# Padding ahead of each expert's rows, last tiles that end with the last row, and a tile table on partitions

## The chip, the cores and the metric

One core of one Trainium2 chip runs the whole program. The metric is the time of one execution on the device in microseconds (us); the profiled execution has a time of its own.

## What is computed

The reference is a sequence of two layers with layer norms. The part that the change touches is the mixture of experts at the end of the second layer, over 4096 tokens of 256 channels, 8 experts with 1024 hidden units each:

```python
def _moe_mlp(x, gate_w, gate_b, w1, w2):
    xf = x.reshape(b * n, d)
    logits = xf @ gate_w + gate_b
    one_hot = jax.nn.one_hot(jnp.argmax(logits, axis=-1), E, dtype=xf.dtype)
    h = jax.nn.gelu(jnp.einsum('td,edh->teh', xf, w1), approximate=True)
    y = jnp.einsum('teh,ehd->ted', h, w2)
    return jnp.einsum('te,ted->td', one_hot, y)
x = x + _msa(_layernorm(x, ln1_w, ln1_b), w_qkv, w_proj)
x = x + _moe_mlp(_layernorm(x, ln2_w, ln2_b), gate_w, gate_b, w1, w2)
x = _layernorm(x + ..., axis=-1)
```

Each token goes through the one expert that its gate scores highest, so a kernel may sort tokens by expert and run each expert on its own tokens.

## The kernel before

Five stages follow each other, each a block of five engine programs with a barrier behind it: wave sampling, projection, attention, `project_and_route`, `experts`. The last two matter here.

`project_and_route` takes the attention's result (Y) in nine chunks (seven of four 128-token tiles, two of two). TensorE turns a chunk (L1922), projects it (L1931), turns the normalised rows (L1941), makes gate scores (L1964) and counts tokens per expert (L1952 to L1955). VectorE adds, takes statistics, finds each token's expert, and gives each token a slot: a row in the scratch tensor `routed`, in which every expert has a region of 4096 + 128 rows. POOL scatters the rows of a chunk to their slots, one indirect DMA per tile (L1733), 32 in all. A routed row holds the normalised token, the residual sum and the token's number. SP loads the chunks of Y and of the residual y0 (L1668, L1671). `next_` counts the next free row of each region; at the end it stands behind each expert's last row.

Then the pads: 128 rows of zeros, with token numbers beyond 4095 (`padrow`), are written behind each expert's last row, so that a tile of 128 rows that begins in the expert's rows never holds anything else. `next_` is cast to whole numbers (`pad`, L1887), SP loads four of these into registers and issues four pads (L1674 to L1677), ACT does the other four (L1789, L1790). Meanwhile VectorE makes the table of tiles (L1895 to L1909): there are always 39 tiles (4096/128 + 7, enough for any routing), and for each the table has its expert (`expert`) and its first row in `routed` (`at`), both as 39 numbers on partition 0. Tiles beyond the last expert's rows begin at the last expert's pads. SP waits for the table, loads the first w1 (L1680), waits for all scatters and pads, and loads the first row tile (L1686).

`experts` runs over the 39 tiles. SP loads 128 rows of `routed` (L2008, eight buffers) and the expert's w1 of 1 MB (L2014, three buffers), with addresses from registers loaded from the table. VectorE turns the rows (L2080), ACT normalises (L2058), TensorE makes the hidden layer (`widen`, L2120, 32 matmuls), ACT the gelu (L2065), TensorE the output (`narrow`, L2130, 16 matmuls, after `widen` of the next tile). VectorE adds the residual and takes statistics, POOL turns the variance (L2038) into a factor (L2040), VectorE normalises (`ex_out`, L2101, four buffers), and POOL scatters the rows to their tokens in `out` (L2043); rows with a token number beyond 4095 are dropped. Before L2038 of tile j POOL waits until the scatter of tile j - 2 has landed.

Of the kernel before, what the change touches and what calls it, by code (L numbers as in the profile page):

```python
# [55 lines left out]
def build(nc, io, dr):  # L56

    with ExitStack() as top:
# [42 lines left out]
        expert, at = sb(top, "expert", [1, MT], I32), sb(top, "tile_row", [1, MT], I32)  # L101
# [1501 lines left out]
def project_and_route(nc, sem, sb, ps, io, dr, ident, weights, w_in, expert, at, first_in, first_loaded, y_out, first_rows, rows_in, w1, w1_in):  # L1603
# [22 lines left out]
    padrow, pad = sb("pg_padrow", [P, ROW]), sb("pg_pad", [1, E], I32)  # L1626
    tiles, start, hop = sb("pg_tiles", [1, E]), sb("pg_start", [1, E]), sb("pg_hop", [1, E])
    below, earlier = sb("pg_below", [1, E, E]), sb("pg_earlier", [1, E, E])
    js, begun, hops = sb("pg_js", [1, MT]), sb("pg_begun", [1, MT, E]), sb("pg_hops", [1, MT, E])
    exf, atf, js128 = (sb("pg_" + n, [1, MT]) for n in ("exf", "atf", "js128"))  # L1630
# [5 lines left out]
    summed, numbered, hotd, counted, placed, padded, route, table = (sem("pg_" + n) for n in (  # L1636
        "summed", "numbered", "hot", "counted", "placed", "padded", "route", "table"))
    sent = [sem(f"pg_sent{i}") for i in range(RING)]
    pads_sent = [sem(f"pg_pads_sent{i}") for i in range(2)]
# [5 lines left out]
    ROUTE, PLACES, CONSTS, TABLE = 5, 4, 13, 14  # L1645
# [14 lines left out]
    with nc.Block() as block, nc.allow_non_contiguous_dma(reason="per-channel vectors"):  # L1660
        @block.sync
        def _(sp):
            for i in range(1, CHUNKS):
                sp.wait_ge(turned, i)
                if FIRST[i] == (B - 1) * BT:
                    for s, n in y_out:
                        sp.wait_ge(s, n)
                sp.dma_start(yc[:, 0:SIZES[i], :], tokens(dr["Y"], i)).then_inc(y_in, 16)  # L1668
                if i >= 2:
                    sp.wait_ge(summed, i - 1)  # L1670
                sp.dma_start(y0[i % 2][:, 0:SIZES[i], :], tokens(dr["y0"], i)).then_inc(y0_in[i % 2], 16)  # L1671
# [9 lines left out]
            row = sp.value_load(at[0:1, 0:1], min_val=0, max_val=E * REGION - P)  # L1681
            for i in range(CHUNKS - RING, CHUNKS):
                sp.wait_ge(sent[i % RING], sends(i))
            for u in range(2):
                sp.wait_ge(pads_sent[u], E // 2 * 16)
# [3 lines left out]
        def _(pool):  # L1689
# [21 lines left out]
            count(js128[:], [[P, MT]])  # L1711
# [31 lines left out]
        def _(a):  # L1743
# [41 lines left out]

            a.wait_ge(consts, CONSTS)
            a.wait_ge(padded, 1)
            for e in range(1, E, 2):
                row = a.value_load(pad[0:1, e:e + 1], min_val=0, max_val=E * REGION - P)  # L1789
                a.dma_start(dr["routed"][bass.ds(row, P), :], padrow[:]).then_inc(pads_sent[1], 16)  # L1790

        @block.vector
        def _(dve):
# [93 lines left out]
            v.tensor_copy(pad[:], next_[0:1, :]).then_inc(padded, 1)  # L1887

            def each_tile(a):
                return a[:].unsqueeze(1).to_broadcast([1, MT, E])  # L1890

            def for_experts(a):
                return a[:].unsqueeze(2).to_broadcast([1, MT, E])

            c.link(v.scalar_tensor_tensor(out=tiles[:], in0=next_[0:1, :], scalar=P / 2 - 0.5, in1=region[0:1, :], op0=ALU.add, op1=ALU.subtract))  # L1895
            c.link(v.tensor_scalar(tiles[:], tiles[:], 1.0 / P, MAGIC, ALU.mult, ALU.add))
            c.did(v.memset(hop[:], 0.0))
            c.link(v.scalar_tensor_tensor(out=earlier[:], in0=tiles[:].unsqueeze(1).to_broadcast([1, E, E]), scalar=MAGIC, in1=below[:],
                                          op0=ALU.subtract, op1=ALU.mult))
            c.did(v.tensor_scalar(hop[:, 1:E], tiles[:, 0:E - 1], MAGIC, -float(P), ALU.subtract, ALU.mult))  # L1900
            c.link(v.reduce_sum(start[:], earlier[:], AX.X))
            c.did(v.tensor_scalar(hop[:, 1:E], hop[:, 1:E], float(REGION), None, ALU.add))
            c.link(v.tensor_tensor(begun[:], for_experts(js), each_tile(start), ALU.is_ge))
            c.link(v.tensor_tensor(hops[:], begun[:], each_tile(hop), ALU.mult))
            c.did(v.reduce_sum(exf[:], begun[:], AX.X))
            c.link(v.reduce_sum(atf[:], hops[:], AX.X))
            c.link(v.tensor_tensor(atf[:], atf[:], js128[:], ALU.add))
            c.did(v.tensor_scalar(expert[:], exf[:], 1.0, None, ALU.subtract))
            c.link(v.tensor_scalar(at[:], atf[:], next_[0:1, E - 1:E], None, ALU.min))  # L1909
            assert c.n == TABLE  # L1910
# [71 lines left out]
def experts(nc, sem, sb, ps, io, dr, ident, w2, weights, expert, at, row, row_in, w1, w1_in):  # L1982
# [17 lines left out]
    with nc.Block() as block:  # L2000
        @block.sync
        def _(sp):
            def load_row(j):
                r = sp.value_load(at[0:1, j:j + 1], min_val=0, max_val=E * REGION - P)
# [5 lines left out]
            def load_w1(j):  # L2010
                e = sp.value_load(expert[0:1, j:j + 1], min_val=0, max_val=E - 1)
# [15 lines left out]
        def _(pool):  # L2027
# [4 lines left out]
            for j in range(MT):  # L2032
                if j >= 2:
                    pool.wait_ge(sent[j % 2], j // 2 * 16)
# [7 lines left out]
                pool.wait_ge(outd, j + 1)  # L2042
                pool.indirect_dma_start(out=out, out_offset=bass.IndirectOffsetOnAxis(ap=row[j % ROWS][:, 2 * C:2 * C + 1].bitcast(I32), axis=0),  # L2043
# [131 lines left out]
```

## Time and profile before

| what | us |
|---|---|
| runs: median (lowest, highest of 3) | 1713.1 (1712.34, 3198.98) |
| profiled execution, its time | 1711.22 |
| profiled execution, its span | 1709.5 |
| TensorE busy in the span | 1559.5 |
| VectorE busy in the span | 1337.7 |
| stage `project_and_route`, about | 1326 to 1417 |
| stage `experts`, about | 1417 to 1709.5 |

Times in the rows are microseconds from the span's start unless marked ns. A row of the chain of waits tells what the program's end was waiting for at that time; a row of the timeline tells what an engine did and, in brackets, how long it had been idle and what ended that. PE is TensorE, PEld its weight loads, DVE VectorE, ACT ScalarE, POOL GpSimd, SP SyncE; a q behind a name means the engine's queue (its sequencer). The granted clock (PEclk) is a share of TensorE's full 2.4 GHz. The highest of the three runs was a disturbed one.

### The profile page before, as it was taken

The numbers are of one execution on the slowest core, as the hardware profiler recorded it, in microseconds if no ns is written. First come the engines' busy times: TensorE is split into PE (matmuls) and PEld (weight loads), VectorE is DVE, ScalarE is ACT, GpSimd is POOL, SyncE is SP. The second block draws the span as 40 slices with busy tenths as digits, with TensorE's granted clock in tenths as the row PEclk, the third lists the DMA queues.
The fourth block names the chain that finished last, engine by engine and source line by source line (L and its number), as shares of the span: only waits on it lengthen the run. The fifth ranks groups of instructions, "written<-read, shape, count | busy, mean of one in ns | idle before, by whom it ended". The sixth has DMA issues, their size and how long they took to land. (4 is left out here: it accounts for less than half of the span.)

```text
span 1709.5 us, 32696 instructions
## 1 busy us (share of the span) xinstructions
PE 1559.5 (91%) x10146; PEld 855.3 (50%) x10146; DVE 1337.7 (78%) x2953; ACT 1017.5 (60%) x1739; POOL 200.1 (12%) x369
## 2 busy tenths in 40 slices
PE   6579999978998999999999999999998877999997
PEld 5466566545554223223323232333222766999997
DVE  4889999835677888888888888988883575777773
ACT  3399999924444777777677777767777442222221
POOL 1211121122110000000000000000000261222222
PEclk9789999989999999999999999999999988999999
DMA  3300110014865422222212221222111567565551
GB/s 104 87 1 20 42 48 20 13 56 148 245 206 202 94 69 51 53 67 68 63 49 64 69 65 43 62 69 68 52 31 44 157 238 267 198 204 205 204 206 54
DMA packets 159152, 171.32 MB, mean 100 GB/s; under 512 B 73102, under 2 KB 119183, under 8 KB 158992
## 3 DMA queue, kind: packets, MB, share of 16 engines
q1 hardware_dynamic: 153008, 155.54, 30.3%
q0 software_dynamic: 4432, 12.66, 1.9%
q8 instruction: 62, 1.02, 0.3%
q10 hardware_dynamic: 1552, 1.30, 0.2%
q14 instruction: 98, 0.80, 0.2%
HBM read 120.73 MB, written 49.23 MB: 99 GB/s over the span
## 5 line engine op out<-in xcount | busy, mean ns | idle before, releaser
L1442 ACT ACTIVATE at_p<-at_pst 128x512 f32<-128x512 f32 x1024 | 539.8, 601 | 218.6 <-PE at_pst L1540 210.0
L1455 DVE TENSOR_REDUCE at_mx<-at_pmx 128x1 f32<-128x512 f32 x980 | 620.0, 681 | 62.0 <-PE at_pmx L1521 61.0
L1521 PE MATMUL at_pmx<-at_k,at_q 96*128 96x512 bf16 x980 | 375.2, 383 | 1.3 <-DVE at_mx L1455 1.2
L1540 PE MATMUL at_pst<-at_q,at_k 99*128 99x512 bf16 x1024 | 351.7, 381 | 14.8 <-ACT at_p L1442 11.5
L1550 PE MATMUL at_pacc<-at_p,at_v 128*32 128x512 f32 x2048 | 272.7, 604 | 0.9 <-ACT at_p L1442 0.7
L1521 PEld LDWEIGHTS at_pmx<-at_k,at_q 96*128 96x128 bf16 x980 | 95.0, 97 | 238.6 <-DVE at_mx L1455 176.6
L491 ACT ACTIVATE ws_A<-ws_steps,par_beta,par_alpha 128x672 f32<-128x672 bf16 (+2 forms) x256 | 200.1, 855 | 4.5 <-issue 3.9
L603 DVE TENSOR_TENSOR ws_AT<-ws_pA,ws_hitT 128x768 f32<-128x768 f32 (+1 forms) x192 | 180.3, 950 | 20.2 <-PE ws_pA L733 19.1
L1540 PEld LDWEIGHTS at_pst<-at_q,at_k 99*128 99x128 bf16 x1024 | 99.2, 98 | 160.4 <-ACT at_p L1442 97.9
L733 PE MATMUL ws_pA<-ident,ws_A 128*128 128x128 f32 x1088 | 151.1, 285 | 25.9 <-ACT ws_A L491 23.5
L733 PEld LDWEIGHTS ws_pA<-ident,ws_A 128*128 128x128 f32 x1088 | 121.0, 145 | 85.6 <-ACT ws_A L491 40.9
L2065 ACT ACTIVATE ex_hT<-ex_pH 128x1024 f32<-128x1024 f32 x39 | 39.9, 1024 | 202.4 <-PE ex_pH L2120 202.4
L2080 DVE STREAM_TRANSPOSE ex_zr<-ex_row 32x64 f32<-32x64 f32 x608 | 143.2, 236 | 20.7 <-DMA ex_row<-scratch_routed 12.8
L2120 PE MATMUL ex_pH<-ex_zT,ex_w 128*128 128x128 f32 x1248 | 147.7, 277 | 2.9 <-ACT ex_zT L2058 2.9
L2120 PEld LDWEIGHTS ex_pH<-ex_zT,ex_w 128*128 128x128 f32 x1248 | 147.2, 194 | 5.4 <-issue 3.4
L2130 PE MATMUL ex_pY<-w,ex_hT 128*128 x624 | 141.2, 379 | 0.7 <-DVE ex_x L2090 0.7
L2130 PEld LDWEIGHTS ex_pY<-w,ex_hT 128*128 128x128 f32 x624 | 115.6, 190 | 15.2 <-issue 1.1
L1696 POOL MEMSET pg_eps<- 128x1 f32 x1 | 0.1, 104 | 799.2 <-POOLq L1328 799.2
L1550 PEld LDWEIGHTS at_pacc<-at_p,at_v 128*32 128x32 f32 x2048 | 40.8, 108 | 93.6 <-ACT at_p L1442 58.5
L755 PE MATMUL ws_acc<-ws_AT,ws_x 128*32 128x384 f32 (+3 forms) x768 | 77.4, 479 | 0.0
L1199 PE MATMUL gp_pQ<-gp_zT,gp_wqkv 128*128 128x512 f32 x128 | 61.7, 608 | 0.0
L1018 ACT ACTIVATE gp_split<-gp_rest 128x512 bf16<-128x512 f32 x32 | 20.1, 630 | 62.3 <-DVE gp_rest L1062 62.3
(249 smaller groups left out, 1490.9 us busy)
## 6 DMA issues: line engine op xcount, KB each, us to landing
ex_w<-in_L_ffn_w SPq DMA_DIRECT2D x39, 1024.0 KB, 5.2
at_q<-scratch_qs SPq DMA_DIRECT2D x192, 64.0 KB, 2.7
at_k<-scratch_ks SPq DMA_DIRECT2D x192, 64.0 KB, 2.7
ex_row<-scratch_routed SPq DMA_DIRECT2D x39, 258.0 KB, 5.0
scratch_v<-gp_v SPq DMA_DIRECT2D x8, 1024.0 KB, 7.8
at_v<-scratch_v SPq DMA_DIRECT2D x32, 256.0 KB, 3.3
w<-in_L_ffn_w SPq DMA_DIRECT2D x16, 512.0 KB, 4.2
scratch_qs<-gp_split SPq DMA_DIRECT2D x16, 384.0 KB, 3.1
```

What stands on the lines that cost most here:

```text
L491: nc.scalar.activation(A[:, h % QUAD, cols(g, r)], KB[g][:, cols(g, r)], ACT.Exp, bias=par["beta"][:, t, h], scale=par["alpha"][:, t, h]). ...
L603: v.tensor_tensor(AT[h // QUAD][:, home(h, m[0]):home(h, m[-1]) + 1, :].rearrange("p s l -> p (s l)"), p[:, 0:len(m) * P], mask, ALU.mult) ...
L733: last = nc.tensor.transpose(p[:, to], a, ident[:])
L755: last = nc.tensor.matmul(acc[hq][h4 * WD:(h4 + 1) * WD, rs[0] * P:(rs[-1] + 1) * P], xb[at][:, j, h * WD:(h + 1) * WD], AT[hq][:, home(h, ...
L1442: a.activation(pt[k // 2 % 4][:, k % 2, :], pst[bank(k)][:], ACT.Exp).then_inc(exped, 1)
L1455: v.reduce_max(mx[u % 2][:, m // 2, m % 2:m % 2 + 1], pmx[bank(m)][:], AX.X).then_inc(red, 1)
L1521: nc.tensor.matmul(pmx[bank(m)][:], qst[u][0:ROWS, h, nt * P:(nt + 1) * P], kst[u][0:ROWS, h, kh * HALF:(kh + 1) * HALF], start=True, stop ...
L1540: nc.tensor.matmul(pst[bank(k)][:], kst[u][:, h, t * P:(t + 1) * P], qst[u][:, h, p * HALF:(p + 1) * HALF], start=True, stop=True).then_in ...
L1550: last = nc.tensor.matmul(pacc[at:at + 2 * DK, :], vst[u][:, s, h, :], pt[(2 * s + p) % 4][:, h, :], start=(s == 0), stop=(s == BT - 1))
L2080: last = v.transpose(zr[j % 2][c * Q:(c + 1) * Q, :, q * Q:(q + 1) * Q], z[q * Q:(q + 1) * Q, :, c * Q:(c + 1) * Q])
L2120: last = nc.tensor.matmul(pH[:, c, :], w1[j % WBUFS][:, k, c * P:(c + 1) * P], zT[:, k, :], start=(k == 0), stop=(k == KC - 1))
L2130: last = nc.tensor.matmul(pY[:], hT[j % 2][:, c, :], w2[:, c, bass.ds(e, 1), :], start=(c == 0), stop=(c == HC - 1))
```

## The change

Three things.

1. The pads go ahead of each expert's rows: the first 128 rows of each region are pad rows, the expert's rows follow. Their place doesn't depend on the routing, so SP writes all eight in the loop over chunks, between the loads of chunks 1 and 2, with fixed addresses; ACT writes none.
2. An expert's last tile ends with its last row. It may begin in the rows of the tile before it (which are then computed and written twice, with the same result) or in the pads. Tiles beyond the last expert's rows repeat its last tile. As two scatters can now write the same token, each scatter waits until the one before it has landed; the wait stands right ahead of the scatter, and that ahead of L2038 goes.
3. The table is computed with a tile on each of 39 partitions, 8 experts along each, instead of 39 x 8 on one partition; `expert` and `at` are read from partition j.

```diff
             for i in range(1, CHUNKS):
+                if i == 2:
+                    sp.wait_ge(consts, CONSTS)
+                    for e in range(E):
+                        sp.dma_start(dr["routed"][e * REGION:e * REGION + P, :], padrow[:]).then_inc(pads_sent, 16)
                 sp.wait_ge(turned, i)
...
-            sp.wait_ge(consts, CONSTS)
-            sp.wait_ge(padded, 1)
-            for e in range(0, E, 2):
-                row = sp.value_load(pad[0:1, e:e + 1], min_val=0, max_val=E * REGION - P)
-                sp.dma_start(dr["routed"][bass.ds(row, P), :], padrow[:]).then_inc(pads_sent[0], 16)
             sp.wait_ge(table, TABLE)
-            e = sp.value_load(expert[0:1, 0:1], min_val=0, max_val=E - 1)
+            e = sp.value_load(expert[0:1, :], min_val=0, max_val=E - 1)
...
-            count(next_[:], [[REGION, E]])
-            count(region[:], [[REGION, E]])
-            count(js[:], [[1, MT]])
+            count(next_[:], [[REGION, E]], base=P)
+            count(region[:], [[REGION, E]], base=P)
+            count(js[:], [[0, 1]], channel=1)
...
-            a.wait_ge(consts, CONSTS)
-            a.wait_ge(padded, 1)
-            for e in range(1, E, 2):
-                row = a.value_load(pad[0:1, e:e + 1], min_val=0, max_val=E * REGION - P)
-                a.dma_start(dr["routed"][bass.ds(row, P), :], padrow[:]).then_inc(pads_sent[1], 16)
...
-            v.tensor_copy(pad[:], next_[0:1, :]).then_inc(padded, 1)
...
-            c.link(v.tensor_tensor(begun[:], for_experts(js), each_tile(start), ALU.is_ge))
+            c.link(v.tensor_scalar(begun[:], start[:], js[:], None, ALU.is_le))
...
+            c.link(v.reduce_sum(lastf[:], gaps[:], AX.X))
+            v.tensor_scalar(expert[:], exf[:], 1.0, None, ALU.subtract).then_inc(table, 1)
+            v.scalar_tensor_tensor(out=at[:], in0=atf[:], scalar=js128[:], in1=lastf[:], op0=ALU.add, op1=ALU.min).then_inc(table, 1)
...
-                r = sp.value_load(at[0:1, j:j + 1], min_val=0, max_val=E * REGION - P)
+                r = sp.value_load(at[j:j + 1, :], min_val=0, max_val=E * REGION - P)
...
-                if j >= 2:
-                    pool.wait_ge(sent[j % 2], j // 2 * 16)
                 pool.wait_ge(aggred, j + 1)
...
                 pool.wait_ge(outd, j + 1)
+                if j:
+                    pool.wait_ge(sent[(j - 1) % 2], (j + 1) // 2 * 16)
                 pool.indirect_dma_start(out=out, ...
```

SP's queue at the end of `project_and_route` before: behind the last chunk load (`first_y<-scratch_y`) stand four times a register load of `pg_pad`, three instructions on registers and a pad (the first of the four is shown), and behind those the loads of the first w1 and the first row tile.

```order
L1671 DMA first_y<-scratch_y 128x2x256 [waits pg_summed]
L1676 TENSOR_LOAD pg_pad [waits pg_padded,pg_consts]
L1676 ISA x2
L1677 ISA
L1677 DMA scratch_routed<-pg_padrow 128x516
```

And after, at the beginning of the stage (line numbers are the changed kernel's): the loads of chunk 1 (Y, y0), the pads, the loads of chunk 2.

```order
L1672 DMA first_y<-scratch_Y 128x4x256 [waits pg_turned]
L1675 DMA pg_y<-scratch_y 128x4x256
L1667 DMA scratch_routed<-pg_padrow 128x516 [waits pg_consts]
L1667 DMA scratch_routed<-pg_padrow 128x516 x7
L1672 DMA first_y<-scratch_Y 128x4x256 [waits pg_turned]
L1675 DMA first_y<-scratch_y 128x4x256 [waits pg_summed]
```

The pads moved from behind all chunk loads to between those of chunk 1 and chunk 2, and lost their register loads and the wait for `pg_padded`.

VectorE's table before, from the last slot on:

```order
L1826 CAST pg_slot<-pg_slotf 128x2
L1887 CAST pg_pad<-pg_next 1x8
L1895 SCALAR_TENSOR_TENSOR pg_tiles<-pg_next,pg_region 1x8
...
L1903 TENSOR_TENSOR pg_begun<-pg_js,pg_start 1x312
L1904 TENSOR_TENSOR pg_hops<-pg_begun,pg_hop 1x312
L1905 TENSOR_REDUCE pg_exf<-pg_begun 1x39
L1906 TENSOR_REDUCE pg_atf<-pg_hops 1x39
L1907 TENSOR_TENSOR pg_atf<-pg_atf,pg_js 1x39
L1908 TENSOR_SCALAR expert<-pg_exf 1x39
L1909 TENSOR_SCALAR tile_row<-pg_atf,pg_next 1x39
```

And after:

```order
L1818 CAST pg_slot<-pg_slotf 128x2
L1880 SCALAR_TENSOR_TENSOR pg_tiles<-pg_next,pg_region 39x8
...
L1890 TENSOR_SCALAR pg_begun<-pg_start,pg_js 39x8
L1891 TENSOR_TENSOR pg_hops<-pg_begun,pg_hop 39x8
L1892 TENSOR_TENSOR pg_gaps<-pg_begun,pg_ends 39x8
L1893 TENSOR_REDUCE pg_exf<-pg_begun 39x1
L1894 TENSOR_REDUCE pg_atf<-pg_hops 39x1
L1895 TENSOR_REDUCE pg_lastf<-pg_gaps 39x1
L1896 TENSOR_SCALAR expert<-pg_exf 39x1
L1897 SCALAR_TENSOR_TENSOR tile_row<-pg_atf,pg_js,pg_lastf 39x1
```

The cast to `pg_pad` is gone, the four long operations have 8 elements on a partition instead of 312, and the operations for an expert's end (`pg_ends`, not shown, `pg_gaps`, `pg_lastf`) are new.

POOL in `experts` before, tiles 1 to 3 (`ex_out` tells that the rows are ready, `ex_sent0` and `ex_sent1` that a scatter has landed):

```order
L2043 DMA out<-ex_out,ex_row 4096x256 [waits ex_out]
L2038 TENSOR_TENSOR ex_ve<-ex_mv,ex_eps 128x1 [waits ex_out,ex_aggr,ex_sent0]
L2040 TENSOR_TENSOR ex_rs<-ex_ve,ex_power 128x1 [waits ex_rstd]
L2043 DMA out<-ex_out,ex_row 4096x256 [waits ex_out]
L2038 TENSOR_TENSOR ex_ve<-ex_mv,ex_eps 128x1 [waits ex_out,ex_aggr,ex_sent1]
```

And after:

```order
L2031 DMA out<-ex_out,ex_row 4096x256 [waits ex_sent0,ex_out]
L2024 TENSOR_TENSOR ex_ve<-ex_mv,ex_eps 128x1 [waits ex_out,ex_aggr]
L2026 TENSOR_TENSOR ex_rs<-ex_ve,ex_power 128x1 [waits ex_rstd]
L2031 DMA out<-ex_out,ex_row 4096x256 [waits ex_sent1,ex_out]
L2024 TENSOR_TENSOR ex_ve<-ex_mv,ex_eps 128x1 [waits ex_out,ex_aggr]
```

The wait for a landing moved from the variance, where it was for the scatter two tiles back, to the scatter, where it is for the one just before.

## Rows read from the trace of the kernel before

**Rows 1.** The page, its first line.

```profile
span 1709.5 us, 32696 instructions
```

**Rows 2.** Chain of waits in the expert stage: start us, us, engine and line.

```profile
1435.86 3.57 PE ex_pH L2120 x32
1439.43 3.46 PE ex_pY L2130 x16
```

**Rows 3.** Chain of waits between the two stages.

```profile
1411.23 5.05 DMA scratch_routed<-pg_padrow
...
1416.56 2.70 DMA ex_row<-scratch_routed
...
1420.98 5.71 PE ex_pH L2120 x32
```

**Rows 4.** Timeline between the stages: start us, us, engine, line, operation.

```profile
1404.96 0.17 DVE L1826 CAST pg_slot<-pg_slotf 128x2 int32<-128x2 f32 x1
1405.17 0.16 DVE L1887 CAST pg_pad<-pg_next 1x8 int32<-1x8 f32 x1
1405.25 0.15 DVE L1895 SCALAR_TENSOR_TENSOR pg_tiles<-pg_next,pg_region 1x8 f32<-1x8 f32 x1
...
1406.66 4.90 SPq L1677 DMA_DIRECT2D scratch_routed<-pg_padrow  x4
1406.67 0.96 POOL L1733 DMA_INDIRECT scratch_routed<-pg_rows,pg_slot  x1 [0.30 <-issue]
1406.78 0.47 DVE L1904 TENSOR_TENSOR pg_hops<-pg_begun,pg_hop 1x312 f32<-1x312 f32 x1
...
1412.91 0.42 SPq L1680 DMA_DIRECT2D ex_w<-in_L_ffn_w  x1
...
1420.32 1.44 SPq L2008 DMA_DIRECT2D ex_row<-scratch_routed  x2
```

**Rows 5.** DMA issues of three stretches: KB each, median us from issue to landing.

```profile
ex_w<-in_L_ffn_w SPq DMA_DIRECT2D x33, 1024.0 KB, 5.2
ex_row<-scratch_routed SPq DMA_DIRECT2D x32, 258.0 KB, 5.0
...
scratch_routed<-pg_rows,pg_slot POOLq DMA_INDIRECT x7, 3.1
...
scratch_routed<-pg_rows,pg_slot POOLq DMA_INDIRECT x32, 4.5
```

**Rows 6.** Routing stage's start: timeline, an issue's landing, stretches (PE, PEld, DVE, ACT, POOL, clock, DMA).

```profile
1337.67 0.37 SPq L1668 DMA_DIRECT2D first_y<-scratch_Y  x1
...
first_y<-scratch_Y SPq DMA_DIRECT2D x1, 512.0 KB, 3.7
...
1342.30 1.04 PE L1922 MATMUL pg_pY<-ident,first_y 128*128 128x128 f32 x8
...
1344.10 0.99 ACT L1750 COPY pg_yT<-pg_pY 128x1024 f32<-128x1024 f32 x1
...
1334.00:1337.00 3.00, 3.00 (x12) 2.43 (x11) 0.14 (x1) 0.00 (x0) 0.00 (x0) 0.64 0.00 0
...
1407.00:1414.00 7.00, 0.00 (x0) 0.00 (x0) 1.60 (x6) 0.00 (x0) 0.63 (x1) 0.50 1.00 366
```

**Rows 7.** Scatters L2043: landings of 33 full tiles, of the last five; timeline of one.

```profile
DMA to landing us min/median/max: 5.6/5.8/6.6
...
out<-ex_out,ex_row POOLq DMA_INDIRECT x5, 2.2
...
1564.55 0.41 DVE L2101 TENSOR_SCALAR ex_out<-ex_x,ex_mv,ex_rs 128x256 f32<-128x256 f32 x1 [1.01 <-POOL ex_rs L2040]
...
1565.77 1.04 POOL L2043 DMA_INDIRECT out<-ex_out,ex_row  x1 [1.25 <-DVE ex_out L2101]
...
1570.71 0.18 POOL L2038 TENSOR_TENSOR ex_ve<-ex_mv,ex_eps 128x1 f32<-128x1 f32 x1 [3.91 <-issue]
```

**Rows 8.** The pause as a stretch: PE, PEld, DVE, ACT, POOL busy, granted clock, DMA share, GB/s.

```profile
1405.00:1419.00 14.00, 0.00 (x0) 0.00 (x0) 3.38 (x16) 0.00 (x0) 2.05 (x4) 0.50 0.87 302
```

More of the change, by code:

```diff
@@ L1625, in project_and_route @@
     slot = sb("pg_slot", [P, TILES], I32)
[L1626 to L1630, printed above, removed]
+    padrow = sb("pg_padrow", [P, ROW])
+    tiles, start, hop, ends = (sb("pg_" + n, [MT, E]) for n in ("tiles", "start", "hop", "ends"))
+    below, earlier = sb("pg_below", [MT, E, E]), sb("pg_earlier", [MT, E, E])
+    begun, hops, gaps = (sb("pg_" + n, [MT, E]) for n in ("begun", "hops", "gaps"))
+    js, js128, exf, atf, lastf = (sb("pg_" + n, [MT, 1]) for n in ("js", "js128", "exf", "atf", "lastf"))
     x2 = [sb(f"pg_x2{i}", [P, T, C]) for i in range(2)]
@@ L1635, in project_and_route @@
     pC = ps("pg_pC", [P, T + 1, E])
-    summed, numbered, hotd, counted, placed, padded, route, table = (sem("pg_" + n) for n in (
-        "summed", "numbered", "hot", "counted", "placed", "padded", "route", "table"))
+    summed, numbered, hotd, counted, placed, route, table = (sem("pg_" + n) for n in (
+        "summed", "numbered", "hot", "counted", "placed", "route", "table"))
     sent = [sem(f"pg_sent{i}") for i in range(RING)]
-    pads_sent = [sem(f"pg_pads_sent{i}") for i in range(2)]
+    pads_sent = sem("pg_pads_sent")
     MAGIC = 1.5 * 2.0 ** 23
@@ L1644, in project_and_route @@
         "turned", "yT", "projected", "added", "stats", "waited", "aggr", "root", "rstd", "n2", "n2T", "zT", "gate"))
[L1645 removed]
+    ROUTE, PLACES, CONSTS, TABLE = 5, 4, 13, 17
     WAITS = 16 * len(weights)
@@ L1886, in _ @@
             dve.wait_ge(placed, CHUNKS)
-            v.tensor_copy(pad[:], next_[0:1, :]).then_inc(padded, 1)
[L1889 to L1895, printed above, removed]
+            last = next_[0:MT, :]
+            c.link(v.scalar_tensor_tensor(out=tiles[:], in0=last, scalar=P / 2 - 0.5, in1=region[0:MT, :], op0=ALU.add, op1=ALU.subtract))
@@ L1896, in _ @@
             c.link(v.tensor_scalar(tiles[:], tiles[:], 1.0 / P, MAGIC, ALU.mult, ALU.add))
             c.did(v.memset(hop[:], 0.0))
-            c.link(v.scalar_tensor_tensor(out=earlier[:], in0=tiles[:].unsqueeze(1).to_broadcast([1, E, E]), scalar=MAGIC, in1=below[:],
+            c.did(v.tensor_scalar(ends[:, 0:1], last[:, 0:1], -float(P), None, ALU.add))
+            c.link(v.scalar_tensor_tensor(out=earlier[:], in0=tiles[:].unsqueeze(1).to_broadcast([MT, E, E]), scalar=MAGIC, in1=below[:],
@@ L1899, in _ @@
                                           op0=ALU.subtract, op1=ALU.mult))
             c.did(v.tensor_scalar(hop[:, 1:E], tiles[:, 0:E - 1], MAGIC, -float(P), ALU.subtract, ALU.mult))
+            c.did(v.tensor_tensor(ends[:, 1:E], last[:, 1:E], last[:, 0:E - 1], ALU.subtract))
             c.link(v.reduce_sum(start[:], earlier[:], AX.X))
             c.did(v.tensor_scalar(hop[:, 1:E], hop[:, 1:E], float(REGION), None, ALU.add))
-            c.link(v.tensor_tensor(begun[:], for_experts(js), each_tile(start), ALU.is_ge))
@@ L1904, in _ @@
-            c.link(v.tensor_tensor(hops[:], begun[:], each_tile(hop), ALU.mult))
+            c.link(v.tensor_scalar(begun[:], start[:], js[:], None, ALU.is_le))
+            c.did(v.tensor_tensor(hops[:], begun[:], hop[:], ALU.mult))
+            c.link(v.tensor_tensor(gaps[:], begun[:], ends[:], ALU.mult))
             c.did(v.reduce_sum(exf[:], begun[:], AX.X))
-            c.link(v.reduce_sum(atf[:], hops[:], AX.X))
-            c.link(v.tensor_tensor(atf[:], atf[:], js128[:], ALU.add))
-            c.did(v.tensor_scalar(expert[:], exf[:], 1.0, None, ALU.subtract))
@@ L2010, in load_w1 @@
             def load_w1(j):
-                e = sp.value_load(expert[0:1, j:j + 1], min_val=0, max_val=E - 1)
+                e = sp.value_load(expert[j:j + 1, :], min_val=0, max_val=E - 1)
                 if j >= WBUFS:
@@ L2124, in narrow @@
             def narrow(j):
-                e = pe.value_load(expert[0:1, j:j + 1], min_val=0, max_val=E - 1)
+                e = pe.value_load(expert[j:j + 1, :], min_val=0, max_val=E - 1)
                 pe.wait_ge(gelu, j + 1)
```

13 lines of the change are left out of this document (6 added, 7 removed).

## The prediction

> **What bounds the kernel now.** I read four views, in this order. First the page: a span of 1709.5 us [rows 1]. Then the chain of waits in the expert stage: from 1435.9 us on it is TensorE alone, 3.57 us of L2120 and 3.46 us of L2130 in turn, so a tile takes 7.03 us and nothing else is on the path until the last tile [rows 2]. 39 tiles run whatever the routing says, before and after, so this stage keeps its length unless a tile is made to wait. Third, the chain between the two stages: pads are issued one after another, the last of them (1411.23) takes 5.05 us to land, only then does SP issue the first row tile (1416.56, landing after 2.70 us), and with a turn and a normalisation behind it TensorE starts tile 0 at 1420.98 [rows 3]. TensorE does nothing from 1405 to 1419 [rows 8]. That gap is what the change can touch. Fourth, the timeline of the gap [rows 4] and of the two other places that are touched: the start of the routing stage [rows 6] and the scatters of the result [rows 7].
>
> **Pads away from the gap.** Before, SP and ACT each load four addresses and issue four pads, SP's last at 1411.23 [rows 3]; only then does SP load the expert number, and the first weights (w1) leave at 1412.91 [rows 4]. After, SP goes from the table straight to w1. I rebuild its times.
>
> The table. A VectorE operation that waits for the one before starts 0.21 us after it (1404.96, 1405.17), one that doesn't 0.08 us after it (1405.17, 1405.25) [rows 4]. Two operations of 312 elements and two sums over 312 cost about 0.47 us each before [rows 4]; after, they run on 39 partitions with 8 elements each, and I price them like the other small operations of these rows (0.15 to 0.17 us). The cast to pad goes; two operations for the ends, one product and one sum come in. From 1405.17 on that is 8 dependent steps at 0.21 and 8 independent ones at 0.08, 2.3 us: the table is ready at 1407.5.
>
> Wait to issue. The pad cast ended at 1405.33 and SP's first pad left at 1406.66 [rows 4]: 1.33 us for wake-up, register load and address. So w1 leaves at 1407.5 + 1.33 = 1408.8 instead of 1412.91. The first row's address is loaded 1.10 us behind it (two row loads start 1.10 us apart, since both and the space between take 1.44 us and one takes 0.34 [rows 4]): 1409.9. It still waits for the last scatter into routed, started at 1406.67 [rows 4] and not moved. Scatters without other traffic land in 3.1 us [rows 5], this one at 1409.8. So no wait is felt.
>
> Landing. In the expert stage a row load that follows its w1 lands in 5.0 us, w1 in 5.2 [rows 5]. So w1 lands at 1414.0 and the row at 1409.9 + 5.0 = 1414.9, where it landed at 1416.56 + 2.70 = 1419.26. Gain **4.3 us** (4.36 rounded down). Bounds: were the row as quick as the 2.70 us of now [rows 3], it would be there at 1412.6, and tile 0 would start 1.72 us behind it (1420.98 less 1419.26), at 1414.3: a gain of 6.6. Were the last scatter to take 4.5 us, the median of all 32 [rows 5], the row would leave at 1411.5 and land at 1416.5: a gain of 2.8. I take 4.3, as w1 with a row behind it is what the expert stage repeats. ACT's four pads run beside SP's and end no later, so they give nothing more.
>
> The clock. Tile 0's L2120 took 5.71 us [rows 3] where later ones take 3.57 [rows 2]: TensorE's granted clock stood at 0.50 (1.2 GHz) in the pause ahead of it [rows 8]. The pause after the change is still some 10 us, 1405 to 1415, so I leave these 2.1 us in. Bounds: 3.57 at full clock, 7.1 at half, so 2.1 less or 1.4 more.
>
> **Pads at the start.** Eight issues without a register load, at about 0.4 us each (an issue takes 0.37 [rows 6]), stand on SP behind the loads of chunk 1. They wait for POOL's constants, and SP's next item, chunk 2's load, isn't issued before 1337.67, when its buffer is free [rows 6]: SP's 3.2 us are hidden. The transfers: eight pads are 2.1 MB; between 1407 and 1414, when these same eight were moving, the engines were full and gave 366 GB/s [rows 6], so 0.72 us each, 5.8 us together. From 1334 to 1337 nothing moved [rows 6]. If the pads start at 1333.6, behind chunk 1, they end at 1339.4. Chunk 2's load took 3.7 us, to 1341.4 [rows 6]; its transfer would start some 0.5 us late. It has room: TensorE turns the chunk at 1342.30 for 1.04 us, and ACT fetches it only at 1344.10 [rows 6], behind four normalisations of its own. So 0.9 us ahead of the turn and 0.76 us behind it are free. Cost **0**. Bounds: 0, and if a pad took 1.2 us the load would land 3.8 us late, 2.1 us beyond its room.
>
> The Trainium skill (DMA: Bandwidth & Descriptors, Queues, rings and completion order) says that a DMA engine takes descriptors in ring order. By that rule chunk 2's load stands behind all eight pads; the rule speaks against this edit, and the sum by it is that of rival A, below, if pads are slow, and that of this paragraph if they are not.
>
> **Scatters of the result.** Each tile's scatter (L2043) now waits until the one before has landed. Queued behind it on POOL is the next tile's variance (L2038), for which VectorE waits. A scatter lands 5.6 to 6.6 us after its start, median 5.8 [rows 7], and starts are 7.03 us apart. POOL needs 0.81 us from the end of its wait to the start (ex_out ends at 1564.96, the scatter starts at 1565.77 [rows 7]). 5.8 + 0.81 = 6.6 is under 7.03, so the ordinary tile meets its wait; the slowest makes the next scatter 0.4 us late, and POOL is idle 3.91 us ahead of L2038 [rows 7], which takes that in. Cost 0 while this cover holds.
>
> At the end it shows. All 39 tiles now write real rows, where the last five scatters, quick to land at 2.2 us [rows 7], carried few. No load runs beside them, as the last w1 is loaded for tile 38 while tile 36 is at work. Bounds for a last scatter of 128 rows of 1 KB: 2.2 us, and 5.8 as in the crowded tiles; the nearest row is a scatter of 128 rows of 2 KB without traffic, 3.1 us [rows 5]. Half the bytes put it at 2.6: **0.4 us** later. At 5.8 it would be 3.6 later.
>
> The Trainium skill (DMA: Bandwidth & Descriptors, Anatomy of one DMA — SWDGE (gpsimd) path) fits a GpSimd DMA as 2.0 us plus bytes over 436 GB/s. For 128 KB that is an estimate of 2.3 us, a cost of 0.1 here and a sum lower by 0.3; the 5.8 us of the crowded tiles disagree with it.
>
> A register load from partition j instead of partition 0 is the same instruction with another address; I price it at 0, as SP and TensorE's sequencer run ahead within the 7.03 us.
>
> **Sum.** -4.3 + 0 + 0.4 = -3.9 us against the profiled execution's 1711.2 us (its span and 1.7 around it): 1707.3. The runs' median of 1713.1 is 1.9 above that execution, so 1709.2 as a median.
>
> **Rivals.**
> - A, 0.12: the early pads eat half the gain. They take 1.2 us each, chunk 2 is 2.1 late: -1.8, 1711.3. For it: the chunk loads stand behind them on one queue. Against: 1.7 us of room.
> - B, 0.06, slower: the scatters become the bound. From a landing of 6.2 us on (6.2 + 0.81 = 7.03) the cycle of scatters is longer than a tile. At 6.6 us in every tile it is 7.41: 33 crowded tiles cost 12.5 us less the 3.9 of cover, 8.6, and the sum is +4.7, 1717.8. For it: the median has only 0.4 us of margin. Against: half of the scatters are under 5.8 us [rows 7], and few rows are added. Over 2% (34 us) it comes only from a landing of 7.5 us.
> - C, 0.10: the clock or the first row goes to its good end: -6.0 to -6.2, about 1707.
> - D, 0.06: the last scatter takes 5.8 us, as those of full tiles do beside w1's megabyte: the tail costs 3.6 and not 0.4, the sum is -0.7, 1712.4, and the change doesn't show. For it: no scatter of 128 result rows has landed faster than 5.6 so far [rows 7]. Against: nothing else moves by then.
>
> **How the numbers follow.** The forecast, 1707.5 to 1711, has 0.66. The range runs from 1705.5 to 1713: it takes in A, C and D, the bounds 2.8 and 6.6 of the gap and either bound of the clock by itself, and leaves out B. About 2% is what a measurement of this kernel can tell from no change. Only B can reach that, at a landing that no scatter here had: faster 0.01, within 0.96, slower 0.03.
>
> **What would show it.** Right: w1's first issue 3.7 us behind the last slot (1405.1 here), the first row's landing near 1415, tile 0 near 1416.6; chunk 2's turn within 0.8 us of its place; scatters 7.03 us apart; the last one landing 2.5 to 3 us after its start. Wrong: a first row that leaves late for the last scatter, or lands later than 1416.5; TensorE idle behind chunk 2's turn; TensorE idle among the tiles; scatter starts that drift away from ex_out.

## The result, and the profile after

The change took 0.2% off: a median of 1709.95 us against 1713.47 us of the kernel before, measured beside it; the ratio is 0.9978, with a 95% interval of 0.9969 to 0.9987. That is the same by the bound of 2%. The profiled execution took 1707.73 us. Its span, from the page's first line, is 3.5 us shorter than that of [rows 1]:

```profile
span 1706.0 us, 32690 instructions
```

Measured from the end of the last slot (L1818, before L1826), the 3.54 us split as follows.

| stretch | before | after | change |
|---|---|---|---|
| up to the routing stage's first turn | 1327.79 | 1327.65 | -0.14 |
| from there to the end of the last slot | 77.34 | 77.43 | +0.09 |
| last slot to tile 0's first hidden matmul | 15.85 | 12.08 | -3.77 |
| tile 0 to the start of the last scatter | 282.72 | 282.66 | -0.06 |
| last scatter's start to the end | 5.81 | 6.15 | +0.34 |

The whole gain is in the gap between the stages. Its chain of waits (start us, us, what), which answers to [rows 3]:

```profile
1406.62 2.85 DMA scratch_routed<-pg_rows,pg_slot
...
1409.79 5.65 DMA ex_row<-scratch_routed
...
1415.48 0.70 PE ex_pZ L2098 x2
...
1416.21 0.81 ACT ex_zT L2046 x2
...
1417.16 5.70 PE ex_pH L2108 x32
```

No pad is in it any more. The last scatter into `routed` lands at 1409.47, the first row leaves 0.3 us later and takes 5.65 us. Tile 0's L2108 still takes 5.70 us. The timeline of the same stretch (start us, us, engine, line, operation), against [rows 4]:

```profile
1404.91 0.17 DVE L1818 CAST pg_slot<-pg_slotf 128x2 int32<-128x2 f32 x1
...
1406.29 0.21 DVE L1890 TENSOR_SCALAR pg_begun<-pg_start,pg_js 39x8 f32<-39x8 f32 x1
...
1407.24 0.20 DVE L1897 SCALAR_TENSOR_TENSOR tile_row<-pg_atf,pg_js,pg_lastf 39x1 int32<-39x1 f32 x1
1408.47 0.40 SPq L1679 DMA_DIRECT2D ex_w<-in_L_ffn_w  x1
1409.79 0.35 SPq L1684 DMA_DIRECT2D ex_row<-scratch_routed  x1
```

The table is done 2.37 us behind the last slot instead of 3.58, as its operations on 39 partitions take 0.2 us and not 0.47. How long w1 and the first row took to land stands in the rows of the DMA issues (KB, us to landing), against [rows 5]:

```profile
ex_w<-in_L_ffn_w SPq DMA_DIRECT2D x1, 1024.0 KB, 6.3
...
ex_row<-scratch_routed SPq DMA_DIRECT2D x1, 258.0 KB, 5.6
```

TensorE's pause stays at the lower level of its clock, as in [rows 8] (PE, PEld, DVE, ACT, POOL busy, granted clock, DMA share, GB/s):

```profile
1405.00:1416.00 11.00, 0.52 (x2) 0.29 (x2) 2.16 (x18) 0.00 (x0) 2.04 (x4) 0.50 0.74 250
```

Where the pads are now, at the start of the routing stage, the timeline against [rows 6]:

```profile
1330.09 6.03 SPq L1667 DMA_DIRECT2D scratch_routed<-pg_padrow  x8
...
1337.39 0.39 SPq L1672 DMA_DIRECT2D first_y<-scratch_Y  x1
...
1342.76 1.09 PE L1910 MATMUL pg_pY<-ident,first_y 128*128 128x128 f32 x8 [0.58 <-DMA first_y<-scratch_Y]
...
1343.89 1.01 ACT L1748 COPY pg_yT<-pg_pY 128x1024 f32<-128x1024 f32 x1
```

The eight issues keep SP for 6.03 us, 0.75 us each; single ones took up to 1.6 us. SP is free 1.3 us before chunk 2's load can leave. That load takes 5.3 us where it took 3.7, and TensorE waits 0.58 us for it. ACT fetches the turned chunk directly behind its own normalisations, so nothing of this reaches the stage's end in this execution.

And the scatters of the result (L2031), against [rows 7]: who waited for one, how long they took to land, and the issues of the last two.

```profile
  POOL out L2031: 3.1, 2
...
DMA to landing us min/median/max: 2.5/6.0/6.6
...
out<-ex_out,ex_row POOLq DMA_INDIRECT x2, 2.5
```

POOL's idle time ahead of two scatters ended with a landing, 3.1 us together. The wait itself is the smaller part of that: the slowest scatter came 1.28 us behind the end of its `ex_out`, where 0.81 us is usual. The chain of waits from 1432 to 1690 is made of TensorE's two lines alone, as before, so neither wait reached it.

### The profile page after: what moved, and what is told of

The parts are those of the page before. It is cut to its first block and busy times, and to the rows that moved or that the text cites. A ratio compares the mean times of both kernels' runs of the same rounds, so it can differ in the third digit from the quotient of the medians.

```text
span 1706.0 us, 32690 instructions
## 1 busy us (share of the span) xinstructions
PE 1558.9 (91%) x10146; PEld 855.2 (50%) x10146; DVE 1336.7 (78%) x2955; ACT 1017.0 (60%) x1739; POOL 200.2 (12%) x369
## 5 line engine op out<-in xcount | busy, mean ns | idle before, releaser
L2108 PE MATMUL ex_pH<-ex_zT,ex_w 128*128 128x128 f32 x1248 | 147.7, 277 | 2.9 <-ACT ex_zT L2046 2.9
L2108 PEld LDWEIGHTS ex_pH<-ex_zT,ex_w 128*128 128x128 f32 x1248 | 147.2, 194 | 5.4 <-issue 3.4
L755 PE MATMUL ws_acc<-ws_AT,ws_x 128*32 128x384 f32 (+3 forms) x768 | 77.4, 479 | 0.0
```

What stands on the lines that cost most here:

```text
L755: last = nc.tensor.matmul(acc[hq][h4 * WD:(h4 + 1) * WD, rs[0] * P:(rs[-1] + 1) * P], xb[at][:, j, h * WD:(h + 1) * WD], AT[hq][:, home(h, ...
L2108: last = nc.tensor.matmul(pH[:, c, :], w1[j % WBUFS][:, k, c * P:(c + 1) * P], zT[:, k, :], start=(k == 0), stop=(k == KC - 1))
```

## The experiments

Each is the changed kernel with one edit, where nothing else is said. Gap is the time from the end of the last slot to tile 0's first hidden matmul; "to the end" is from the last slot to the start of the last scatter. Ratios are to the kernel before, timed beside each.

| kernel | median us | ratio, interval | gap | to the end |
|---|---|---|---|---|
| before (profiled execution) | | | 15.85 | 298.57 |
| after | 1709.95 | 0.9978, 0.9969 to 0.9987 | 12.08 | 294.74 |
| after, run again | 1709.79 | 0.9974, 0.9962 to 0.9986 | 11.31 | 296.22 |
| pads in the gap | 1713.74 | 0.9995, 0.9982 to 1.0008 | 15.65 | 298.33 |
| before, with the new table's shape | 1715.28 | 1.0006, 0.9991 to 1.0020 | 16.61 | 298.86 |
| table on one partition | 1709.63 | 0.9975, 0.9963 to 0.9988 | 12.84 | 295.25 |
| pads twice | 1718.84 | 1.0028, 1.0015 to 1.0041 | 11.13 | 296.11 |
| before, with the new wait | 1714.66 | 0.9998, 0.9982 to 1.0014 | 16.59 | 301.86 |
| first w1 on ACT's queue | 1711.58 | 0.9988, 0.9975 to 1.0001 | 12.16 | 294.44 |
| row ahead of w1 | 1713.01 | 0.9988, 0.9972 to 1.0003 | 11.96 | 296.59 |
| row ahead, both addresses first | 1710.92 | 0.9976, 0.9961 to 0.9990 | 10.71 | 295.63 |
| that, w1 in halves | 1709.85 | 0.9974, 0.9960 to 0.9988 | 9.79 | 292.20 |
| that, pause filled | 1709.36 | 0.9975, 0.9962 to 0.9987 | 9.83 | 292.37 |
| that, second row early | 1706.93 | 0.9958, 0.9941 to 0.9975 | 10.88 | 291.85 |

**Pads back in the gap, without register loads.** What did the pads cost there, the loading of their addresses or the writing?

```diff
+            sp.wait_ge(placed, CHUNKS)
+            for e in range(0, E, 2):
+                sp.dma_start(dr["routed"][e * REGION:e * REGION + P, :], padrow[:]).then_inc(pads_sent[0], 16)
             sp.wait_ge(table, TABLE)
```

ACT writes the other four, and the early ones are gone.

> The changed kernel with its pads (fixed addresses, ahead of the rows) put back behind the last placed slot: four on SP, four on ACT. The gap is counted from the end of the last slot to the start of tile 0: 15.85 us in the kernel before, 12.08 in the changed one. My theory: of the 3.8 us, the register loads and the serial issue were the larger part, the pads' transfers the smaller. Pads leave from 1405.5 to 1407.2, are moved by about 1413, the row leaves at 1413.5 and lands at 1416.4: gap 13.0 us, span 1 us above the changed kernel's. Rival: the transfers and landings of eight pads are the price whatever the issue costs, and the gap is back at 15.5 to 16 us.

The timeline and then the chain of waits of that kernel:

```profile
1407.28 3.10 SPq L1675 DMA_DIRECT2D scratch_routed<-pg_padrow  x4
```

```profile
1409.26 8.95 DMA scratch_routed<-pg_padrow
...
1418.42 2.75 DMA ex_row<-scratch_routed
```

SP was through with its pads at 1410.4, and ACT's last one left 2.0 us behind the last slot. It landed 10.96 us behind the slot all the same, where the last pad of the kernel before landed 11.15 behind it. The gap was 15.65 and not 13.0. So the theory that the register loads were the price fell: the rest is the writing of 2.1 MB in this place, beside the last scatters and w1. It holds up even what doesn't wait for it: the first w1, which waits for no pad, took 8.41 us and landed 13.26 us behind the slot, where it landed 9.68 behind it with the pads early.

**The new table's shape in the kernel before.** The table is computed on 39 partitions, pads and scatters stay as they were.

> The kernel before with one edit: its table of tiles on 39 partitions, pads where they were. My theory: the table is done about 1.2 to 1.4 us sooner, but SP is at its pads until 1411.6 and doesn't look at it before: gap 15.85 us, no gain. Rival: the shorter table gives its 1.2 us by itself.

The table was ready 2.31 us behind the last slot, 1.3 earlier, and w1 left 7.78 us behind it as before, since SP stood at its pads. The gap was 16.61, 0.76 more than in the kernel before, as the last pad landed 0.6 us later behind the slot (11.73 us). Nothing is gained, as foretold. In the chain of waits the last pad still holds the row:

```profile
1412.32 5.66 DMA scratch_routed<-pg_padrow
```

**The table on one partition in the changed kernel.** The reverse: pads early, the table as long operations on partition 0.

```diff
-    begun, hops, gaps = (sb("pg_" + n, [MT, E]) for n in ("begun", "hops", "gaps"))
+    begun, hops, gaps = (sb("pg_" + n, [1, MT, E]) for n in ("begun", "hops", "gaps"))
```

> The changed kernel with its table of tiles on one partition, as before the change (39 x 8 numbers along it, and one product and one sum more than before). My theory: the first weights wait for the table one for one. The table is done 2.0 us later (1409.5 instead of 1407.4), w1 and the row leave 2 us later, the gap is 14.0 us instead of 12.1. Rival: the row waits for the last scatter's landing (1409.5) and w1 has room, so the gap grows by less than 0.7 us.

The table came 1.98 us later and w1 left 1.98 us later, but tile 0 began only 0.76 us later: w1 and the row then landed faster.

```profile
ex_w<-in_L_ffn_w SPq DMA_DIRECT2D x1, 1024.0 KB, 5.1
...
ex_row<-scratch_routed SPq DMA_DIRECT2D x1, 258.0 KB, 4.4
```

That is between the two theories. By these two traces about 0.8 of the 3.8 us belong to the table once the pads are away, the other 3 to the pads; between the medians (1709.63 and 1709.95) nothing of it is to be seen. Run again, the changed kernel itself had a gap of 11.31, so two executions of one kernel differ here by as much as the table is worth, and its share (0.8 us by the one, 1.5 by the other) stays open.

**Pads twice.** Eight more pads, to an unused tensor, behind the eight: where does the cover at the stage's start end?

```diff
+                    for e in range(E):
+                        sp.dma_start(dr["spare"][e * P:(e + 1) * P, :], padrow[:]).then_inc(pads_sent, 16)
```

> The changed kernel with twice the pads at the early place: eight more of the same size go to an unused scratch tensor, right behind the eight. My theory: the early place is free only as far as its room goes (chunk 2's load landed at 1342.7 in the changed kernel, its turn ended 0.04 us before ScalarE came for it, so the room is used up). The load leaves at about 1342.4 and lands at 1348, the routing stage is 5.3 us longer from its first turn to the last slot. Rival: the stage has slack elsewhere (the other chunks are behind TensorE), and gives back most of it: under 2 us.

```profile
1337.03 4.89 SPq L1669 DMA_DIRECT2D scratch_spare<-pg_padrow  x8
1341.96 0.62 SPq L1674 DMA_DIRECT2D first_y<-scratch_Y  x1
...
1352.03 1.97 PE L1912 MATMUL pg_pY<-ident,first_y 128*128 128x128 f32 x8 [8.74 <-DMA first_y<-scratch_Y]
```

Here the early writes do cost: the stage took 88.2 us instead of 77.4, 10.8 more and twice what was expected. The load of chunk 2 left 4.6 us late, as SP was issuing, and then took 10.0 us behind the pads; TensorE waited 8.74 us, and its granted clock was 0.51 from 1347 to 1357. Eight pads about fit into the cover, sixteen do not. "About", because the cover was used up in every other execution with early pads that was profiled. The timeline of the fullest one among those with TensorE at full clock there (the kernel of the last experiment):

```profile
1345.16 1.09 PE L1919 MATMUL pg_pY<-ident,first_y 128*128 128x128 f32 x8 [2.25 <-DMA first_y<-scratch_Y]
...
1346.29 1.02 ACT L1750 COPY pg_yT<-pg_pY 128x1024 f32<-128x1024 f32 x1 [1.66 <-PE pg_pY L1919]
```

ACT, which waited for nothing in the first execution of the changed kernel, waited for the turn there for 1.66 us, and 0.5 to 3.0 us in the others. From the first turn to the last slot the nine executions with eight early pads took 76.83 to 80.64 us, their median 77.43; the four with late pads took 76.45 to 77.91. In most the rest of the stage takes the delay in. In two it did not: 79.05 us in the one shown, and 80.64 with the row ahead of w1, where the turn itself ran at the lower clock (1.97 us instead of 1.09).

**The new wait in the kernel before.** Only the wait of the scatters is moved.

```diff
-                if j >= 2:
-                    pool.wait_ge(sent[j % 2], j // 2 * 16)
...
+                if j:
+                    pool.wait_ge(sent[(j - 1) % 2], (j + 1) // 2 * 16)
                 pool.indirect_dma_start(out=out, ...
```

> The kernel before with one edit: each scatter of the result waits for the landing of the one before (the wait ahead of the variance goes). My theory: no tile is longer, as 5.8 + 0.81 us is under a tile's 7.03; from tile 0's start to the last scatter 282.7 us, as before, and the last landing 2.15 us after its start. Rival: the scatters become the bound, every tile with a landing over 6.2 us costs its excess, up to 8.6 us in all.

```profile
  DMA out<-ex_out,ex_row: 7.5, 5
```

The row says what ended POOL's idle time ahead of five scatters, 7.5 us in all; the slowest of them came 1.29 us behind its `ex_out`, where 0.81 us is usual. Yet the chain of waits from 1446 to 1690 is TensorE alone, and the last landing was 2.15 us as before. The median landing of all scatters is 6.0 us here, and 5.8 in the kernel with the old wait: the 0.2 us more come with the wait and not with the new rows (5.96 us or more in every profiled execution with the new wait, 5.84 or less in the two without it). How the wait does it is not shown. The wait costs nothing in any place that the trace shows. From tile 0 to the last scatter it was 2.6 us longer all the same, for the reason of the last section: tiles 0 and 1 ran partly at the lower clock (6.68 and 5.44 us). The ratio is 1 within its interval.

**The first w1 on ACT's queue.** The row then leads SP's queue; w1 goes out from ACT.

```diff
-            sp.dma_start(w1[0][:], io["L0_ffn_w1"][bass.ds(e, 1), :, :]...
+            a.wait_ge(table, TABLE)
+            e = a.value_load(expert[0:1, :], min_val=0, max_val=E - 1)
+            a.dma_start(w1[0][:], io["L0_ffn_w1"][bass.ds(e, 1), :, :]...
```

> The changed kernel with the first w1 issued by ACT, the first row by SP as before. My theory: the row lands late (5.65 us after its issue) as it stands in SP's queue behind 1 MB of w1. On a queue of its own it lands within 2.7 to 3.6 us, at about 1413; w1 lands at 1414.8 to 1415.5 and tile 0 starts with it: gap 10.1 to 10.6 us instead of 12.1, span 1.5 to 2 us below the changed kernel's. Rival: the DMA engines are full, the two only trade places, and w1 lands so much later that the gap stays at 12 us.

```profile
ex_w<-in_L_ffn_w ACTq DMA_DIRECT2D x1, 1024.0 KB, 6.5
...
ex_row<-scratch_routed SPq DMA_DIRECT2D x1, 258.0 KB, 5.3
```

On a queue of its own the row takes 5.3 us, within what it takes behind w1 in one queue (5.65 us, and 4.57 when that kernel ran again), and the gap is 12.16, as the rival had it. Its place in SP's queue is not what holds it. By the packets that the trace lists, the pieces of a transfer, w1 was moving from 1410.60 to 1415.57, and the first packet of the row began at 1413.94, 2.6 us behind its issue; with the row issued ahead of w1 (the second kernel of the next experiment) it began 1.0 us behind. The Trainium skill (DMA: Bandwidth & Descriptors, Queues, rings and completion order) says that each DMA engine goes round the queues that have work, a packet of one and then of the next. By it, if its packets are those that the trace lists (4096 bytes for w1, 2064 for the row), the row should wait for about twice its own bytes: an estimate of 2.7 us (the row ahead of w1, next experiment) and 1.4 us for 0.52 MB at the 366 GB/s of [rows 6], 4.1 in all. The 5.3 us are above it. Of the 2.6 us that the row takes longer here than ahead of w1, 1.6 lie ahead of its first packet; what kept that one is not shown.

**The row ahead of w1.** One queue, the other order. First with each address loaded right ahead of its load, then with both addresses loaded before either load:

```diff
             e = sp.value_load(expert[0:1, :], min_val=0, max_val=E - 1)
-            sp.dma_start(w1[0][:], ...
             row = sp.value_load(at[0:1, :], min_val=0, max_val=E * REGION - P)
...
             sp.dma_start(first_rows[0][:], dr["routed"][bass.ds(row, P), :]).then_inc(rows_in[0], 16)
+            sp.dma_start(w1[0][:], ...
```

> The changed kernel with the first row issued ahead of the first w1, both by SP. My theory: the row leaves at 1409.6, when the last scatter has landed, and lands 2.7 us later at 1412.4; w1 leaves at about 1410.8 and lands 5.2 to 6.3 us later, 1416.0 to 1417.1, and tile 0 starts with it: gap 11.0 to 12.0 us. Rival: w1's landing is set by the queue's 1.3 MB, not by its place, and comes at 1415.5: gap 10.5 us.

> The changed kernel with the first row ahead of the first w1, and both addresses loaded into registers before the wait for the last scatter, so that w1 leaves 0.4 us behind the row (1.2 us in the run with the row first). My theory: the row lands 2.7 us after its issue, 7.5 us from the last slot's end; w1 leaves at 5.2 and needs 5.1 to 5.9 us, as in the two runs where it left after the scatters had landed: 10.3 to 11.1, and tile 0 starts with it, instead of 12.1. Rival: w1's landing doesn't follow its issue here, and tile 0 stays at 11.9 to 12.1.

In the first the row landed after 2.69 us, 7.52 behind the last slot. Then w1 is the one that is late, by the chain of waits:

```profile
1416.35 5.92 DMA ex_w<-in_L_ffn_w
```

It left 6.00 us behind the slot: a gap of 11.96, hardly a gain. With both addresses loaded first it left at 5.37, took 5.30 us, and the gap was 10.71, as expected. Ahead of w1 the row is quick, and 1 MB of weights is then the longer leg.

**w1 in halves.** TensorE may begin with half of the hidden units.

```diff
+            for half in range(2):
+                cols = slice(half * HID // 2, (half + 1) * HID // 2)
+                sp.dma_start(w1[0][:, :, cols], ...).then_inc(w1_in[3 * half], 16)
...
+                    if j == 0 and c == HC // 2:
+                        pe.wait_ge(w1_in[WBUFS], 16)
```

> The variant with the row first and one wait, and the first w1 in two halves by hidden columns, each with a semaphore of its own; TensorE waits for the second half only at its middle. My theory: the first half leaves at 5.2 us from the last slot's end and lands at 9.0 to 9.8, the normalised row is ready at 9.2, tile 0 starts at 9.2 to 9.9 instead of 12.1, and the second half (by 11.1) is there before it is wanted (2.9 us into the tile): 2.2 to 2.9 us below the changed kernel. Rival: the halves land together, and tile 0 starts as with one w1 (10.3 to 11.1).

The first half landed 4.4 us after its issue and tile 0 began 9.79 us behind the slot, as expected. The chain of waits shows what is late next:

```profile
1413.56 4.71 DMA ex_row<-scratch_routed
...
1423.29 3.81 PE ex_pH L2112 x32
```

Tile 1 needs its row of slots. SP issues it behind the stage's barrier, at 1413.56, and VectorE then takes 4 us for its 16 turns. Tile 1 begins 17.15 us behind the slot; in the changed kernel it was 19.69.

**The pause filled.** TensorE repeats 37 matmuls on the identity, which nothing reads, from the last slot on, so that its clock is up for tile 0.

```diff
+            for _ in range(28):
+                nc.tensor.matmul(pY[:, 0, 0:P], ident[:], ident[:], start=True, stop=True)
```

> The variant with w1 in halves, and TensorE kept at work in the pause by 37 matmuls (128x128, identity by identity) whose results nobody reads: 28 behind the last count, 4 ahead of the first row's turn, 5 behind it. It measures what the low clock of tiles 0 and 1 costs. My theory: the granted clock is up when tile 0 starts, its L2120 takes 3.6 to 4.5 us instead of 5.7, and from tile 0's start to the last scatter it is 280.3 to 281.5 us, where it was 282.3 to 282.7 with one low stretch and 284.6 to 285.3 with a second one in tile 1 or 2. Tile 0 starts at 9.8 to 10.3 us from the last slot's end. Rival: the clock is set by something that the filling doesn't change (the DMA load of the pause), tile 0 takes 5.7 us, and the stretch stays at 282.3 us or more.

The stretches (columns as in [rows 8]) and the timeline:

```profile
1405.00:1415.00 10.00, 9.46 (x74) 9.10 (x72) 2.25 (x18) 1.31 (x3) 2.06 (x5) 0.89 0.60 206
1415.00:1419.00 4.00, 3.84 (x32) 3.65 (x32) 1.59 (x7) 0.90 (x2) 0.00 (x0) 1.00 1.01 373
```

```profile
1415.01 3.84 PE L2114 MATMUL ex_pH<-ex_zT,ex_w 128*128 128x128 f32 x32 [0.26 <-DMA ex_w<-in_L_ffn_w]
...
1422.32 3.81 PE L2114 MATMUL ex_pH<-ex_zT,ex_w 128*128 128x128 f32 x32 [3.47 <-ACT ex_zT L2050]
```

The clock was back at 1.00 (2.4 GHz) ahead of tile 0, which took 3.84 us where it had taken 5.70: the low clock's price, 1.9 us. But tile 1 began 17.14 us behind the slot, as without the filling. The 1.9 us became a wait of TensorE for tile 1's rows.

**The second row early.** ACT issues tile 1's row right behind the table; SP's own load of it at the second tile is gone.

```diff
+            a.wait_ge(table, TABLE)
+            row = a.value_load(at[1:2, :], min_val=0, max_val=E * REGION - P)
...
+            a.dma_start(first_rows[1][:], dr["routed"][bass.ds(row, P), :]).then_inc(rows_in[1], 16)
...
-            load_row(1)
```

> The filled pause (37 matmuls on work that nothing reads) with one more edit: ScalarE issues the load of tile 1's row of slots, directly behind the table, and SyncE's own load of it at the second tile is gone. Theory (tile 1 waits for its row, which left 7.8 us after the last slot behind the first tile's work, and then for 16 transposes of 4 us): the row leaves about 4.8 to 5 us after the last slot, lands at 8 to 9.5, the transposes are done near 13, and tile 1 starts right behind tile 0 at about 15.6 us after the last slot instead of 17.1; from the last slot to the last scatter 290.9 us instead of 292.4. Rival (the transfers share the DMA engines with the first w1 and the w1 of tile 1): the first w1 or the first row lands later by what the second row brings, tile 0 starts later than 9.8 us after the last slot, and tile 1 stays at 17 or later; to the last scatter 292.4 us or more.

```profile
1411.47 0.37 ACTq L1791 DMA_DIRECT2D ex_row<-scratch_routed  x1
...
1417.47 3.81 PE L2120 MATMUL ex_pH<-ex_zT,ex_w 128*128 128x128 f32 x32
...
1421.32 1.02 ACT L2063 ACTIVATE ex_hT<-ex_pH 128x1024 f32<-128x1024 f32 x1 [2.69 <-PE ex_pH L2120]
1422.23 0.87 ACT L2056 ACTIVATE ex_zT<-ex_zr,pg_lnb,pg_lnw 128x128 f32<-128x128 f32 x2
1423.20 2.02 PE L2120 MATMUL ex_pH<-ex_zT,ex_w 128*128 128x128 f32 x16 [1.92 <-ACT ex_zT L2056]
```

The row left 4.88 us behind the slot and its turns were through 13 us behind it, as the theory had it. As the rival had it, the first row and the first half of w1 landed later (8.67 and 10.24 us, against 7.44 and 9.79), and tile 0 began at 10.88. Tile 1 began at 16.61, and not for its row any more: ACT does the gelu of tile 0 first and normalises tile 1 behind it. So 0.5 us is what the trace shows. This kernel has the lowest median of all, 1706.93 us; its interval (0.9941 to 0.9975) still touches that of the changed kernel (0.9969 to 0.9987). In the one trace, 2.9 us are gained from the last slot on (291.85 against 294.74) and 1.6 given back at the pads, above. It is the best version found. ACT's order was not tried; the weights of tile 1 landed 16.15 us behind the slot, so a better order alone could bring tile 1 forward by some 0.5 us at most.

## Why the prediction was right, and where a term was off

The forecast was 3.9 us less against the profiled execution; it was 3.5. Point by point:

- **The gap.** The mechanism was right, and most of its steps to within 0.3 us: the table at 1407.44 (1407.5 foretold), w1 leaving at 1408.47 (1408.8), the row at 1409.79 (1409.9). The term that was mis-sized is the landing. "A row load that follows its w1 lands in 5.0 us, w1 in 5.2" was taken from the expert stage; here the row took 5.65 and w1 6.3, so the row landed at 1415.44 and not 1414.9, and the gain was 3.8 us instead of 4.3. Run again, the same kernel had 4.57 us and a gap of 11.31: the 5.0 lies within what one execution and the next give. So does the gain of 4.3: where the edit leaves the gap alone, it was 15.85 and 16.59 us with the late pads (the second with the new wait) and 12.08, 11.31 and 11.13 with the early ones (the third with pads twice), 3.8 to 5.5 us apart. Also "no wait is felt" for the last scatter was missed by a little: its landing is what the chain shows ahead of the row.
- **Why the pads had cost that much.** The prediction followed SP's queue: address loads, issues, then w1. The sum came out since the pads went away whole. With the address loads alone gone, the gap is 15.65 us of 15.85. What the place behind the last slot could not bear is the writing itself.
- **The clock.** The pause was left at its lower level and tile 0 with its 2.1 us; it took 5.70 us as before. The filled pause shows 1.9 us for it, close to what the rows gave.
- **Pads at the start.** Cost 0 holds for the profiled execution (0.09 us over the stage), but with some luck, as the terms behind it were too small. The issues took 6.03 us and not 3.2; 1.3 us of room was left on SP. The last pad landed at 1341.19, where the transfers were to end at 1339.4. Chunk 2's load took 1.6 us longer, where 0.5 was foretold, so TensorE waited 0.58 us for it, where no wait was foretold, and of the room behind the turn 0.04 us was left. In the other executions with eight early pads the turn was late beyond its room, by 0.5 to 3 us, so the mechanism of rival A is there; most of it is taken in later in the stage, which the prediction had not counted on. (Rival A's own sum leaves out the 0.5 us that its paragraph starts from: with them the load is 4.3 us late and 2.6 beyond its room.) With pads twice that cover was gone too. The trace agrees with the ring order that the Trainium skill tells (DMA: Bandwidth & Descriptors, Queues, rings and completion order): the load landed at 1342.7, 1.5 us behind the last pad.
- **Scatters.** Cost 0 was right, on a smaller margin: the median landing was 6.0 us and not 5.8, so 0.2 us below the 6.2 from which rival B starts. The wait by itself, in the kernel before, gave the same 6.0 us and left TensorE's chain whole.
- **The tail.** 0.34 us against 0.4: the last scatter landed in 2.50 us, where 2.16 had been and 2.6 was foretold. The estimate of 2.3 us from the Trainium skill's fit (DMA: Bandwidth & Descriptors, Anatomy of one DMA — SWDGE (gpsimd) path) is 0.2 below the measurement.

## What to carry to other kernels

A write that doesn't depend on data belongs where the DMA engines are idle, not where its neighbours in the program text are; look for such a stretch in the table of stretches, count the issues on the queue as well as the bytes, and leave room, as the next execution may need more of it. What such a move is worth is the landing of what was queued behind, and that is known only to half a microsecond from rows of another stage. When several things end nearly together, as row, weights, clock and the second row do here, taking away one shows the next: the row ahead, w1 in halves, the filled pause and the second row each moved the wait on to the next of them.

## What had not been expected

**A second stretch at the lower clock.** The changed kernel run again (its chain of waits):

```profile
1417.71 6.33 PE ex_pH L2108 x32
...
1425.95 5.44 PE ex_pH L2108 x32
```

Its stretch from 1426 on (columns as in [rows 8]):

```profile
1426.00:1430.00 4.00, 4.00 (x22) 4.00 (x23) 3.77 (x17) 0.00 (x0) 0.00 (x0) 0.57 0.79 299
```

Tile 0's 6.33 us and tile 1's 5.44 stand against 5.70 and 3.81 in the first execution: from tile 0 to the last scatter 284.91 us instead of 282.66. TensorE's granted clock fell to 0.50 once more in tile 1, at 1426.4, after it had been back at 1.00. Ahead of tile 1 TensorE had been idle for 1.9 us, in the first execution as in this one. Five of the profiled executions have this and the others don't, whatever their edits: some 2.0 to 2.6 us, as much as the effects that were to be measured. That the medians hardly tell the halves of w1 or the filled pause from the changed kernel, where the traces show 2.5 us from the last slot on, may come from it; one trace of each cannot settle that.

**Issues that stall.** Eight stores of 258 KB in a row took SP 6.03 us where single issues take 0.35 to 0.4 us, with no register load between them.
